# Scattering two edge tables with and without a bounds check on the indirect transfers

## The chip, the cores and the metric

The kernel runs on one core of a Trainium2 chip. The metric is the device time of one execution in microseconds. The kernel before takes 2523.29 us (median of 3 runs, 2522.48 to 2526.78).

## The reference

Two blocks of a network on 2500 nodes with 256 features, each added to its input.

- Graph attention: `q`, `k`, `v` are three 256x256 projections of the normalised `x` (4 heads of 64). For each of 42,500 listed edges `alpha = q[dst] . k[src] / 8`; a softmax over the edges of one `dst`; the weighted sum of `v[src]`; plus a skip projection, gelu and a layer norm.
- Experts: a second attention with 4 heads of 4 over 131,072 listed edges plus 2500 self-loops gives 4 scores for each node. The two best pick and weight two of four networks (256 to 512 to 256 with gelu).

```
alpha = jnp.einsum('ehc,ehc->eh', q[dst], k[src]) * scale
a = jnp.exp(alpha - m[dst]); a = a / (segment_sum(a, dst)[dst] + 1e-16)
agg = segment_sum(a[:, :, None] * v[src], dst)
```

An edge may be listed more than once, and then counts as often.

## The kernel before, in words

The kernel makes both attentions dense. For each block it keeps a table of 2500 x 2500 words in HBM, where word (dst, src) is the logarithm of how often the edge is listed, or -1e29 where it isn't. A row of scores plus a row of the table goes into the softmax.

How a table is made:

1. ScalarE's queue fills the table with -1e29 by one DMA (L762).
2. VectorE turns the edge list into keys (dst * 2500 + src), sorts them (L1021 and L1022, a network of compare steps), stores and reloads them through HBM so that equal keys can be counted (`relist`, L332), and writes the list of cells and of counts (`place`, L1111 to L1133). For a key that is listed several times one entry gets the count; the others are sent to junk cells behind the table, a cell of its own for each, so that no cell occurs twice. ScalarE takes the logarithm (L775).
3. GpSimd scatters the words: `scatter` (L450 to L461) issues one indirect transfer for each column of the lists, 128 words of 4 bytes each, one from each partition, to 128 cells of the table. Table a has 333 columns, table b 1024.

`scatter(ta)` runs first and `scatter(tb)` right behind it, on one engine, 1357 transfers in all. Four semaphores (lanes) take turns by groups of 16 transfers; before a lane is used again, GpSimd waits for the landing of its 16 transfers from 64 transfers earlier. SyncE waits for all transfers of a table (`wait_scattered`, L365) and then loads the table by pieces of 125 rows (L353). The first attention needs table a, the second table b. The second attention (L1305, L1314, L938, L707, L719) runs behind everything else; the network of the experts (L901, L1272) needs no table b and runs ahead of it.

Of the kernel before, what the change touches and what calls it, by code (L numbers as in the profile page):

```python
# [65 lines left out]
def build(nc, x, src_a, dst_a, Wq, bq, Wk, bk, Wv, bv, Wskip, bskip, gamma, beta, Wgat, att_src, att_dst,  # L66
          b_gat, g_gamma, g_beta, W1, b1, W2, b2, edge_index, out):
    ctx = ExitStack()
    with ctx:
# [363 lines left out]
        @block.gpsimd  # L433
        def _(pool):
            pool.iota(part_no[:], pattern=[[0, 1]], base=0, channel_multiplier=1).then_inc(const_ready, 1)
            pool.memset(keys_a[0], float(DUMMY)).then_inc(const_ready, 1)
            pool.memset(fill, FILL).then_inc(const_ready, 1)
            pool.memset(ident[:], 0.0).then_inc(const_ready, 1)
            pool.memset(eps[:], LN_EPS).then_inc(const_ready, 1)
            pool.memset(ones_row[:], 1.0).then_inc(const_ready, 1)  # L440
            pool.memset(ones_col[:], 1.0).then_inc(const_ready, 1)
            pool.memset(zeros[:], 0.0).then_inc(const_ready, 1)
            pool.memset(minus[:], -1.0).then_inc(const_ready, 1)
            pool.memset(tops_row[:], 0.0).then_inc(const_ready, 1)
            for t in (ta, tb):
                pool.iota(t["pos"], pattern=[[1, t["listed"]]], base=0, channel_multiplier=t["listed"],
                          allow_small_or_imprecise_dtypes=True).then_inc(const_ready, 1)
            pool.wait_ge(const_ready, 12)
            pool.affine_select(out=ident[:], in_=ident[:], compare_op=ALU.not_equal, fill=1.0, base=0,
                               pattern=[[-1, 128]], channel_multiplier=1).then_inc(const_ready, 1)  # L450

            def scatter(t):

                pool.wait_ge(t["celled"], 1)
                pool.wait_ge(t["valued"], 1)
                for k in range(t["listed"]):
                    turn, lane = divmod(k // GROUP, LANES)
                    if turn > 0 and k % GROUP == 0:
                        pool.wait_ge(t["scattered"][lane], 16 * GROUP * turn)
                    pool.indirect_dma_start(t["table"], bass.IndirectOffsetOnAxis(ap=t["cell"][:, k:k + 1], axis=0),  # L460
                                            t["value"][:, k:k + 1], None, bounds_check=t["cells"] - 1,  # L461
                                            oob_is_err=True).then_inc(t["scattered"][lane], 16)

            pool.wait_ge(ta["filled"], 16)
            scatter(ta)
            pool.wait_ge(tb["filled"], 16)
            pool.wait_ge(diag_stored, 16)
            scatter(tb)


# [961 lines left out]
```

## Time and profile before

| | |
|---|---|
| median of 3 runs | 2523.29 us (2522.48 to 2526.78) |
| the profiled execution, its own time | 2529.78 us |
| its span, first to last instruction | 2528.0 us |
| GpSimd busy | 1345.4 us, 53% of the span |
| mean granted TensorE clock | 0.818 |

How to read it: the span is the time from the first to the last instruction of the program; the 1.8 us between it and the execution's own time lie around it. An engine's busy time counts its own instructions. GpSimd's time in an indirect transfer ends before its words have landed; the landing is shown apart. "issue" is idle time of an engine for which the profile shows no wait. An engine with "q" behind its name (POOLq, SPq) is its sequencer, which hands the instructions to the engine.

### The profile page before, as it was taken

What the parts mean: (1) busy time and instruction counts of PE and PEld (TensorE: products, weight loads), DVE (VectorE), ACT (ScalarE), POOL (GpSimd) and SP (SyncE); (2) the same over time, 40 slices, a digit from 0 to 9 for tenths busy, and PEclk for the clock granted to TensorE, in tenths of its full rate; (3) what the DMA queues carried; (4) which work ended last, traced back from release to release, by engine and by line L of the source; (5) the groups of instructions that cost most, each with busy time, mean ns of one, the idle gap of its engine ahead of it and who ended that gap; (6) DMA issues with size and microseconds to landing.
All of it is one profiled execution on the core that took longest, in us unless ns stands there. A gap on an engine that the chain in (4) does not pass through costs nothing.

```text
span 2528.0 us, 35711 instructions
## 1 busy us (share of the span) xinstructions
PE 1538.5 (61%) x13007; PEld 1172.9 (46%) x13007; DVE 1266.5 (50%) x2150; ACT 1058.6 (42%) x1819; POOL 1345.4 (53%) x1374
## 2 busy tenths in 40 slices
PE   0017771000899999999989999000001888888881
PEld 0004540000567766666779999000001667666660
DVE  8979998000455555555521111000002888888867
ACT  0002220000477777777753333000001877777771
POOL 0017777777777777777777777777774000000000
PEclk9996665555899999999999999555555999989895
DMA  9894001001211111211133111000001212121135
GB/s 275 243 275 109 13 13 36 1 1 27 49 44 43 44 44 44 46 45 45 25 93 115 34 42 34 1 1 1 0 1 48 61 40 60 40 57 42 40 80 143
DMA packets 99807, 148.61 MB, mean 59 GB/s; under 512 B 53194, under 2 KB 67158, under 8 KB 94162
## 3 DMA queue, kind: packets, MB, share of 16 engines
q1 hardware_dynamic: 36218, 96.17, 13.9%
q10 hardware_dynamic: 20032, 50.00, 7.0%
q0 software_dynamic: 43424, 0.78, 1.3%
q8 instruction: 69, 1.13, 0.2%
q14 instruction: 64, 0.52, 0.1%
HBM read 80.05 MB, written 66.80 MB: 58 GB/s over the span
## 4 chain that ended last, share of the span: by engine, by line
POOL 52%; issue 21%; PE 13%; DVE 7%; ACT 3%; DMA 2%; POOLq 2%; SPq 0%; ACTq 0%; DVEq 0%
POOL table_b L460 39%; POOL table_a L460 13%; PE O L719 6%; PE TP L707 4%; PE S L707 3%; DVE spare L1021 2%; DVE spare L1022 2%; POOLq L460 2%; ACT PT L952 1%; ACT QK L938 1%; DVE VS L1403 1%; DVE QK L1403 1%; DMA counts<-order_a 0%; DMA order_a<-spare 0%; DVE spare L1026 0%
## 5 line engine op out<-in xcount | busy, mean ns | idle before, releaser
L460 POOL DMA_INDIRECT table_b<-value_b,cell_b x1024 | 1000.5, 977 | 312.0 <-issue 312.0
L460 POOL DMA_INDIRECT table_a<-value_a,cell_a x333 | 341.4, 1025 | 276.9 <-ACT value_a L775 175.8
L1314 DVE CUSTOM_DVE_ANT_0 QK<-QK,counts 125x2500 f32<-125x2500 f32 x80 | 217.5, 2755 | 359.0 <-DMA counts<-table_b 359.0
L707 PE MATMUL TP<-ident,QK 125*125 125x125 f32 x800 | 133.4, 312 | 415.0 <-ACT QK L938 415.0
L938 ACT ACTIVATE QK<-QK,nm 125x2500 f32<-125x2500 f32 x80 | 190.1, 2376 | 373.1 <-DVE nm L1314 373.1
L522 PE MATMUL S<-QK 64*125 64x500 f32 x800 | 207.4, 630 | 198.1 <-DVE tops L1157 198.0
L707 PEld LDWEIGHTS TP<-ident,QK 125*125 125x125 f32 x800 | 111.5, 214 | 435.6 <-issue 426.4
L1157 DVE CUSTOM_DVE_ANT_0 L<-S,counts 125x1000 f32<-125x1000 f32 (+1 forms) x120 | 121.2, 1025 | 329.6 <-DMA counts<-table_a 189.1
L817 ACT ACTIVATE PT<-TP 125x500 f32<-125x500 f32 x400 | 219.2, 584 | 155.9 <-PE TP L540 123.0
L719 PE MATMUL O<-PT,HV 125*4 125x125 f32 x3200 | 211.9, 279 | 10.4 <-ACT PT L952 10.4
L557 PE MATMUL O<-PT,VS 125*64 125x125 f32 x3200 | 212.1, 276 | 0.0
L557 PEld LDWEIGHTS O<-PT,VS 125*64 125x64 f32 x3200 | 169.7, 136 | 45.0 <-ACT PT L817 14.3
L1157 DVE CUSTOM_DVE_ANT_0 spare<-S,counts 125x1000 f32<-125x1000 f32 (+1 forms) x120 | 118.3, 1023 | 139.4 <-PE TP L540 90.3
L522 PEld LDWEIGHTS S<-QK 64*125 64x125 f32 x800 | 68.1, 189 | 258.2 <-DVE tops L1157 203.2
L827 ACT ACTIVATE L<-L,nm 125x2500 f32<-125x2500 f32 x40 | 95.1, 2379 | 198.9 <-DVE nm L1171 198.9
L901 ACT ACTIVATE PT<-S,b_sb 128x125 f32<-128x125 f32 x320 | 90.4, 367 | 179.5 <-PE S L654 178.2
L1021 DVE TENSOR_TENSOR spare<-spare 128x512 f32<-128x512 f32 (+1 forms) x283 | 160.5, 567 | 9.7
L719 PEld LDWEIGHTS O<-PT,HV 125*4 125x4 f32 x3200 | 135.8, 88 | 60.4 <-ACT PT L952 21.7
L1022 DVE TENSOR_TENSOR spare<-spare 128x512 f32<-128x512 f32 (+1 forms) x283 | 158.3, 560 | 0.0
L1272 DVE TENSOR_TENSOR counts<-S,QK 125x256 f32<-125x256 f32 x80 | 34.0, 425 | 246.7 <-PE S L665 246.7
L654 PEld LDWEIGHTS S<-VS,QK 128*128 128x128 f32 x1280 | 153.4, 193 | 3.2
L654 PE MATMUL S<-VS,QK 128*128 128x125 f32 x1280 | 153.8, 276 | 0.0
(191 smaller groups left out, 2324.3 us busy)
## 6 DMA issues: line engine op xcount, KB each, us to landing
table_a<-L ACTq DMA_DIRECT2D x1, 24414.1 KB, 121.7
table_b<-L ACTq DMA_DIRECT2D x1, 24414.1 KB, 224.1
counts<-table_a SPq DMA_DIRECT2D x20, 1093.8 KB
counts<-table_b SPq DMA_DIRECT2D x20, 1093.8 KB
table_b<-value_b,cell_b POOLq DMA_INDIRECT x1024
raw<-counts SPq DMA_DIRECT2D x20, 448.0 KB
table_a<-value_a,cell_a POOLq DMA_INDIRECT x333, 2.2
VS<-raw SPq DMA_DIRECT2D x10, 448.0 KB
```

Source lines behind the costliest of these rows:

```text
L460: pool.indirect_dma_start(t["table"], bass.IndirectOffsetOnAxis(ap=t["cell"][:, k:k + 1], axis=0), t["value"][:, k:k + 1], None, bounds_ch ...
L522: last = pe.matmul(S[0:T, 2 * i + s % 2, 0:SEG], qT[i * C:(i + 1) * C, p, t * T:(t + 1) * T], kT[i * C:(i + 1) * C, p, s * SEG:(s + 1) * S ...
L557: last = pe.matmul(O[i * C:(i + 1) * C, c:c + T], V[0:T, k, h * C:(h + 1) * C], PT[0:T, ring_of(p, s, i), j * T:(j + 1) * T], start=(k == ...
L654: last = pe.matmul(S[:, 1 + e % 2, f * T:(f + 1) * T], w1_sb[:, e, k, f * 128:(f + 1) * 128], xt_all[:, t, k, :], start=(k == 0), stop=(k ...
L707: last = pe.transpose(TB[ring_of(p, s, i)][0:T, j * T:(j + 1) * T], SC[2 * p + i][0:T, k * T:(k + 1) * T], ident[0:T, 0:T])
L719: last = pe.matmul(O[32 * i:32 * i + NEXP, (2 * odd + p) * T:(2 * odd + p + 1) * T], HV[0:T, k, h * NEXP:(h + 1) * NEXP], PT[0:T, ring_of( ...
L817: act.activation(PT[0:T, ring_of(p, s, i), :], TP[i][0:T, 0:SEG], ACT.Copy).then_inc(a["kept"], 1)
L938: act.activation(SC[h][0:T], SC[h][0:T], ACT.Exp, bias=nm[0:T, h:h + 1], scale=-1.0, accum_out=dens[0:T, t, h:h + 1]).then_inc(b["exp_done ...
L1021: v.tensor_tensor(dst_p[:, :, 0, :], src_p[:, :, 0, :], src_p[:, :, 1, :], ALU.min)
L1022: ordered(v.tensor_tensor(dst_p[:, :, 1, :], src_p[:, :, 0, :], src_p[:, :, 1, :], ALU.max))
L1157: v.tensor_tensor_reduce(out=LB4[h][0:T, c0:c1].rearrange("p (s n) -> p s n", n=SEG), in0=S[0:T, 2 * i:2 * i + len(segs), 0:SEG], in1=coun ...
L1314: v.tensor_tensor_reduce(out=e, in0=e, in1=counts[t % 2][0:T].rearrange("p (s n) -> p s n", s=NSEG), scale=-1.0, scalar=FLOOR, op0=ALU.add ...
```

## The change

The call that issues the transfer loses `bounds_check` and `oob_is_err`. Nothing else differs; the lists of cells, their order, the semaphores and their waits are the same. All cells of the lists lie inside the tables.

```
--- before.py
+++ after.py
@@ -458,8 +458,7 @@
                     if turn > 0 and k % GROUP == 0:
                         pool.wait_ge(t["scattered"][lane], 16 * GROUP * turn)
                     pool.indirect_dma_start(t["table"], bass.IndirectOffsetOnAxis(ap=t["cell"][:, k:k + 1], axis=0),
-                                            t["value"][:, k:k + 1], None, bounds_check=t["cells"] - 1,
-                                            oob_is_err=True).then_inc(t["scattered"][lane], 16)
+                                            t["value"][:, k:k + 1], None).then_inc(t["scattered"][lane], 16)
```

In the program before, a register move stands ahead of each of the 1357 transfers: it writes the bound (6,292,624 for table a, 6,381,072 for table b) into a register. The transfer's instruction names that register, and the record that belongs to it holds the table's size in bytes (25,524,292 for table b). In the program after, there is no register move, the instruction names no register, and the size in the record is zero. GpSimd's 1357 transfers stand in the same order; no instruction of another engine is changed. As a line is dropped, all lines of the kernel behind L460 have numbers one lower after.

## Rows read from the trace of the kernel before

**Rows 1.** The page's parts 1 and 4: GpSimd's busy time, the chain
```profile
PE 1538.5 (61%) x13007; PEld 1172.9 (46%) x13007; DVE 1266.5 (50%) x2150; ACT 1058.6 (42%) x1819; POOL 1345.4 (53%) x1374
...
POOL 52%; issue 21%; PE 13%; DVE 7%; ACT 3%; DMA 2%; POOLq 2%; SPq 0%; ACTq 0%; DVEq 0%
POOL table_b L460 39%; POOL table_a L460 13%; PE O L719 6%; PE TP L707 4%; PE S L707 3%; DVE spare L1021 2%; DVE spare L1022 2%; POOLq L460 2%; ACT PT L952 1%; ACT QK L938 1%; DVE VS L1403 1%; DVE QK L1403 1%; DMA counts<-order_a 0%; DMA order_a<-spare 0%; DVE spare L1026 0%
```

**Rows 2.** Waits, longest in total: engine, line, releaser, us in total, times, longest
```profile
DVE QK L1314 <- DMA counts<-table_b: 359.0, 1, 359.0
POOL table_b L460 <- issue: 312.0, 1024, 0.3
...
DVE L L1157 <- DMA counts<-table_a: 189.1, 1, 189.1
...
POOL table_a L460 <- ACT value_a L775: 175.8, 1, 175.8
...
POOL table_a L460 <- issue: 101.2, 332, 0.3
```

**Rows 3.** SyncE's own waits, same columns
```profile
SPq L365 <- DMA table_b<-value_b,cell_b: 370.2, 3, 329.5
...
SPq L365 <- DMA table_a<-value_a,cell_a: 200.1, 2, 142.8
```

**Rows 4.** Chain in order of time at the end of table b: start, us, what
```profile
1932.99 0.97 POOL table_b L460
1933.96 0.30 issue
1934.26 2.14 DMA table_b<-value_b,cell_b
1936.40 0.02 issue
1936.42 0.03 SPq L365
1936.44 0.03 issue
1936.47 0.30 SPq L353
1936.78 0.05 issue
1936.83 6.96 DMA counts<-table_b
1943.79 0.02 issue
1943.81 0.07 DVE QK L1314
```

**Rows 5.** GpSimd in order of time: start, us, what, idle before and releaser
```profile
621.71 0.97 POOL L460 DMA_INDIRECT table_a<-value_a,cell_a  x1 [0.30 <-issue]
622.99 0.97 POOL L460 DMA_INDIRECT table_b<-value_b,cell_b  x1 [0.30 <-issue]
624.26 0.97 POOL L460 DMA_INDIRECT table_b<-value_b,cell_b  x1 [0.30 <-issue]
```

**Rows 6.** Line L460, whole span: ns min/median/max, first and last start
```profile
L460 POOLq MOVE  x1357: 29/29/29, 179.3 to 1918.7; - x194
L460 POOL DMA_INDIRECT table_b<-value_b,cell_b x1024: 967/972/3156, 623.0 to 1934.3; - x171
L460 POOL DMA_INDIRECT table_a<-value_a,cell_a x333: 967/974/2203, 180.1 to 621.7; - x167
```

**Rows 7.** Line L460, window 0 to 190 us
```profile
L460 POOLq MOVE  x19: 29/29/29, 179.3 to 189.1; - x19
L460 POOL DMA_INDIRECT table_a<-value_a,cell_a x7: 972/1030/1543, 180.1 to 189.4; - x7
```

**Rows 8.** GpSimd in order of time, start of the program
```profile
2.27 0.09 POOL L441 MEMSET ones_col<- 128x1 f32 x1
2.31 0.10 POOL L442 MEMSET zeros<- 128x20 f32 x1
2.36 0.09 POOL L443 MEMSET minus<- 1x1 f32 x1
2.39 0.20 POOL L444 MEMSET tops_row<- 1x129 f32 x1
2.55 1.35 POOL L446 IOTA L<- 128x333 f32 x2
```

**Rows 9.** Groups of GpSimd's instructions, window 180 to 440 us: count, busy, mean ns
```profile
L460 POOL DMA_INDIRECT table_a<-value_a,cell_a x190 | 202.3, 1065 | 233.4 <-ACT value_a L775 175.8 <-issue 57.6
```

**Rows 10.** The same, window 440 to 1937 us
```profile
L460 POOL DMA_INDIRECT table_a<-value_a,cell_a x144 | 140.2, 974 | 43.9 <-issue 43.9
```

**Rows 11.** Engines by stretch: us, busy and count of PE, PEld, DVE, ACT, POOL; clock
```profile
180.00:440.00 260.00, 157.97 (x487) 100.80 (x488) 242.97 (x355) 54.82 (x159) 202.28 (x190) 0.64 0.20 50
440.00:623.00 183.00, 2.05 (x6) 0.34 (x2) 3.08 (x4) 2.43 (x2) 139.12 (x145) 0.51 0.02 1
623.00:1936.40 1313.40, 923.98 (x7673) 713.27 (x7673) 386.17 (x1006) 589.27 (x1068) 1000.49 (x1024) 0.85 0.15 37
1936.40:2528.00 591.60, 453.32 (x4840) 357.63 (x4840) 483.33 (x396) 407.90 (x584) 0.00 (x0) 0.87 0.25 65
```

## The prediction, made before the result was known

> **What bounds the kernel now.** I read the page's chain first [rows 1]: GpSimd's transfers at L460 hold 39% and 13% of the span, and most of the 21% "issue" is, as rows 2 show, the idle time between them. GpSimd is busy for only 53% of the span, less than TensorE, but by the chain it sets the end of the first three quarters. The waits tell why [rows 2]. VectorE waits 189.1 us in one piece for table a and 359.0 us in one piece for table b. GpSimd itself waits only once, 175.8 us for the first values; after that its idle time is 101.2 us in 332 pieces and 312.0 us in 1024 pieces of at most 0.3 us. SyncE has reached its wait for table b 329.5 us before it ends [rows 3]. So from 180.1 us, when the first transfer starts, to 1934.3 us, when the last one does, the time is 1357 transfers on one engine, back to back.
>
> At the end of table b the chain goes from the last transfer over its landing (2.14 us) and the load of 125 rows (6.96 us) to VectorE's first instruction of the second attention at 1943.81 us [rows 4]. What follows, 591.6 us from 1936.4 to the end [rows 11], uses nothing of GpSimd and doesn't change by itself; it starts earlier or later.
>
> The unit of the sum is thus the distance from one transfer's start to the next. For table b it is 622.99 to 1934.26 us in 1023 steps [rows 5, 4], or 1.282 us; the plain step is 1.27 to 1.28 us, of which 0.97 us is the instruction and 0.30 us the pause [rows 5]. For table a it is 180.1 to 623.0 us [rows 6] over 333 steps, 1.330 us. One nanosecond on each transfer is 1.36 us of the kernel, if nothing eats it. Nothing does: table a comes 189 us before VectorE would be the limit, table b 359 us. A whole 0.2 us off every transfer would take 67 us from table a and 271 us from both, inside these reserves. The same on the other side: any growth of the transfer goes to the end in full.
>
> **The change part by part.** First the 1357 register moves. Each takes 29 ns [rows 6], 39.4 us together, and it is tempting to book them as a gain. The rows say no. The last of them starts at 1918.7 us and the last transfer at 1934.3, so the sequencer is 15.6 us, some 12 transfers, ahead of the engine [rows 6]. At the start of the scatter it runs up that lead: 19 moves have started by 189.1 us, when 7 transfers have [rows 7]. In that stretch the moves are about (189.1 - 179.3) / 18 = 0.54 us apart, which is what the sequencer needs for one transfer with its move; the engine needs 1.28 us. The sequencer is thus more than twice as fast as what it feeds, and its work is covered by the engine's. I cost the moves at nothing. If that cover were gone they would be worth 39 us, no more. The pause of 0.30 us between two transfers isn't the sequencer's either, for the same reason: the next transfer is already queued. It belongs to GpSimd's own program.
>
> What is left is the check itself, inside the 1.28 us that GpSimd's own program takes for 128 cells. The trace doesn't show the check by itself; all 1357 transfers carry it. Bounds from the nearest rows:
>
> - From below: the check costs nothing, because it is made whether or not a bound is given, or beside other work.
> - A check made on many cells at once. GpSimd's own passes give its size [rows 8]: a memset of 128x20 starts 2.36 - 2.31 = 0.05 us before the next, one of 128x1 2.31 - 2.27 = 0.04 us. 19 more columns of 128 are thus some 10 ns (with the rounding of the rows, up to 20), and the smallest whole instruction about 40 ns. A compare and a choice on 128 cells are less than the second and nearer to the first. I estimate 15 ns for each transfer, the middle of 10 and 20.
> - A check made cell by cell. Two iotas of 333 and 1024 columns take 1.35 us together [rows 8], about 1.0 ns a column with their fixed part. 128 cells one after the other, at one such step for each, are at most 128 ns; with the memsets' slope of 0.8 ns (15 ns over 19 columns) 101 ns. I take 104 ns, near the slope, since the iotas' 1.0 ns holds a fixed part. Two steps for each cell would be 208 ns. It isn't excluded: 972 ns over 128 cells are 7.6 ns a cell, room for seven or more such steps, so much of the instruction may well be cell by cell.
> - Below nothing: a loss is not excluded, since the instruction without a bound may run through another piece of GpSimd's program, which no row shows.
>
> I take the 15 ns. The sum, on the profiled execution: 2529.8 - 1357 x 0.015 = 2529.8 - 20.4 = 2509.4 us. That execution is 6.5 us above the median of the runs, so the time is 2523.3 - 20.4 = 2503 us. Of the 20.4 us, 5.0 come from table a and 15.4 from table b. What is late next is the same thing, table b, by more than 300 us.
>
> A rule of the Trainium skill that speaks against a gain stands in "DMA: Bandwidth & Descriptors", section on the anatomy of one DMA on the gpsimd path: in the fixed 2 us of such a DMA the generation of descriptors is a small part, and many descriptors can be emitted before their incremental cost shows. By that rule the work per cell would be too small for a check to matter, and the sum would be 2523 us. The trace agrees on the landing (2.14 us [rows 4]) but not on what it means here: the engine is held for 0.97 us by each transfer, whatever the landing takes.
>
> A second rule, from "GPSIMD Engine Reference", section on elementwise cycle accounting: branching that depends on the data costs GpSimd about 12 cycles an element. An estimate from that page with its clock of 1.2 GHz would be 128 x 10 ns = 1.28 us for a check that branches for each cell. The instruction with its check takes 0.97 us [rows 5], so the trace excludes that price, and such a branch isn't what can be saved.
>
> **Contention.** While VectorE sorts (180 to 440 us, VectorE busy for 243 of 260 us [rows 11]) the transfers take 1065 ns in the mean [rows 9], after it 974 [rows 10]. That is 190 x 91 ns = 17 us in all, and the change doesn't remove it. A shorter transfer may be held up all the more there; should these 190 transfers lose their gain, it is 3 us of the 20.
>
> **The rivals.**
>
> *The check costs nothing on GpSimd.* For it: the length of the instruction is nearly constant, 967 to 972 ns [rows 6]; the test may be made anyway against a largest value. Against it: a change of 4 ns on each transfer would already show (1357 x 0.004 = 5.4 us), and few pieces of code that do less take the same time to 4 ns. The time is 2523 us.
>
> *The check is cell by cell.* For it: the 7.6 ns a cell. Against it: only that the rows can't tell such work from a fixed part, such as what is done for each queue. The time is 2523.3 - 1357 x 0.104 = 2523.3 - 141.1 = 2382 us; with two steps a cell 2241 us.
>
> *The path without a bound is longer.* This one makes the kernel slower. Its place is the 0.97 us at L460, its price unknown; the nearest row for a transfer with something more to do or to wait for is the 1065 ns against 974 [rows 9, 10], so up to 91 ns, or 2523.3 + 123.5 = 2647 us; half of it, 2585 us, is what I would expect of the case. It decides from 4 ns a transfer on. For it: nothing in the profile but that the instruction is a different one. Against it: less is asked of it.
>
> *The moves count after all.* If the 29 ns were on the path, 2523.3 - 39.4 = 2484 us. Rows 6 and 7 speak against it.
>
> *The change doesn't do what it says.* The moves are gone, the instruction names no register and its record no size, so GpSimd is told of no bound. What it does with that is the first rival.
>
> **How the numbers follow.** A check of many cells at once, about 15 ns (4 to 40): 0.31. Nothing: 0.27. Cell by cell (40 ns up): 0.24. Moves count: 0.03. Longer path: 0.15. A measurement of this kernel can tell about 0.2%, or 5 us, from no change. So faster by more than that 0.58, within it 0.27, slower 0.15. The likeliest case's own range is 2469 to 2518 us. The whole range goes down to 2340 us (135 ns a transfer, which takes in one step a cell and leaves out two, about 0.07) and up to 2532 us (the rest of the slower case, about 0.12, left out).
>
> **What would show it right or wrong.** L460's moves gone from the sequencer, and the pause of 0.30 us still there: if the pause falls by 29 ns or more, the reading of the sequencer's lead is wrong. The median of the transfer at 957 ns or so in place of 972: that is my term. At 972, the first rival; below 930, the second; above 976, the third. VectorE's waits for table a and b shorter by 5 and some 15 us. The stretch from the first load of table b to the end within 2 us of 591.6 us; if it moves by more, the gain or loss isn't all GpSimd's. The forecast is wrong if the step between two transfers isn't 10 to 25 ns shorter.

## The result and the profile after

The kernel after takes 2506.94 us (median of 4 runs, 2501.14 to 2516.9) against 2525.03 us of the kernel before (4 runs). The ratio is 0.9939 with a 95% interval from 0.9911 to 0.9967: 0.6% faster, by 8 to 22 us. The profiled execution of the kernel after is the slowest of its four, 2516.9 us with a span of 2515.1 us; before it was 2529.8 and 2528.0. (Where an experiment was timed, its ratio is to runs of the kernel before on the same chip.)

Line L460 of the kernel after over the whole span, the answer to [rows 6]. The columns are ns min/median/max, then the first and the last start in us.

```profile
L460 POOL DMA_INDIRECT table_b<-value_b,cell_b x1024: 954/958/2619, 619.4 to 1920.1; - x171
L460 POOL DMA_INDIRECT table_a<-value_a,cell_a x333: 954/961/2209, 180.6 to 618.1; - x167
```

There is no row for register moves any more. The typical transfer of table b takes 958 ns where it took 972; the minimum fell from 967 to 954. GpSimd in order of time shows that the pause is as it was, the answer to [rows 5]:

```profile
701.43 0.96 POOL L460 DMA_INDIRECT table_b<-value_b,cell_b  x1 [0.30 <-issue]
702.70 0.96 POOL L460 DMA_INDIRECT table_b<-value_b,cell_b  x1 [0.31 <-issue]
703.96 0.96 POOL L460 DMA_INDIRECT table_b<-value_b,cell_b  x1 [0.30 <-issue]
```

So the step is 1.26 to 1.27 us. The waits of the kernel after, the answer to [rows 2] (us in total, times, longest):

```profile
DVE QK L1313 <- DMA counts<-table_b: 348.8, 1, 348.8
POOL table_b L460 <- issue: 312.3, 1024, 0.3
...
DVE L L1156 <- DMA counts<-table_a: 184.5, 1, 184.5
```

VectorE's wait for table a is 4.6 us shorter, that for table b 10.2 us. The idle time between transfers hasn't changed. And the stretches, the answer to [rows 11] (us, busy time and count of PE, PEld, DVE, ACT, POOL; then clock, DMA share, GB/s):

```profile
180.00:440.00 260.00, 151.86 (x485) 96.67 (x487) 242.92 (x354) 55.24 (x160) 201.15 (x192) 0.66 0.20 51
440.00:619.40 179.40, 2.95 (x8) 0.68 (x4) 3.89 (x4) 2.43 (x2) 136.10 (x143) 0.50 0.02 1
619.40:1922.20 1302.80, 923.29 (x7673) 713.37 (x7673) 385.75 (x1006) 589.73 (x1068) 989.63 (x1024) 0.85 0.15 38
1922.20:2515.10 592.90, 454.75 (x4840) 358.55 (x4840) 483.34 (x396) 408.26 (x584) 0.00 (x0) 0.86 0.25 65
```

GpSimd is busy for 989.6 us with table b where it was 1000.5. What follows table b takes 592.9 us where it took 591.6. While VectorE sorts, 180 to 440 us, the mean transfer takes 1052 ns, the answer to [rows 9] (count, busy us, mean ns, idle before):

```profile
L460 POOL DMA_INDIRECT table_a<-value_a,cell_a x192 | 202.0, 1052 | 234.5 <-ACT value_a L774 176.3 <-issue 58.2
```

In sum: from the first to the last transfer it was 1934.3 - 180.1 = 1754.2 us, and is 1920.1 - 180.6 = 1739.5 us. That is 14.7 us less. 1357 transfers by 14 ns would be 19.0 us, so 4.3 us of the gain aren't there in this execution. They have a place. Line L460 from 700 to 1301 us, first of the kernel before:

```profile
L460 POOL DMA_INDIRECT table_b<-value_b,cell_b x471: 967/972/1152, 699.5 to 1300.1; - x157
```

then of the kernel after:

```profile
L460 POOL DMA_INDIRECT table_b<-value_b,cell_b x473: 954/958/1157, 700.2 to 1300.6; - x158
```

The longest are alike, but their number isn't. Before, 8 transfers of this stretch are over 1030 ns, after 30. Together these are longer than the median by 0.9 us before and by 4.5 us after. They come in pairs, mostly 25 transfers (31.9 us) after the last pair: at 741.91, 773.82, 805.69 and 837.60 us, and four transfers later at 747.15, 779.05 and 810.92. The timeline of the kernel after around one of them (start, us, engine, what):

```profile
740.65 0.96 POOL L460 DMA_INDIRECT table_b<-value_b,cell_b  x1 [0.30 <-issue]
...
741.35 0.43 DVE L1215 TENSOR_TENSOR yz<-yz,rows_ln 125x256 f32<-125x256 f32 x1
...
741.80 0.42 DVE L1216 TENSOR_TENSOR yz<-yz,rows_ln 125x256 f32<-125x256 f32 x1
...
741.91 1.15 POOL L460 DMA_INDIRECT table_b<-value_b,cell_b  x1 [0.30 <-issue]
```

The long transfer starts 0.11 us after the start of an operation of VectorE on two SBUF operands, one of the layer norm that the first attention does once per tile. Of the 30, 16 start in this way within the norm's operations at L1215 to L1217 and 14 within the scaling at L1229, all of them 0.10 to 0.22 us after the operation's start. Each is longer than the median by what was left of the operation when it started, less 0.12 to 0.14 us. In the lines shown, 0.31 us of the operation were left and the transfer is longer by 0.19 us. So it looks held until that operation ends. Of the 189 transfers of this stretch that start within L1156, an operation of 1.2 us that reads one operand from PSUM, the longest takes 967 ns. An operation on SBUF alone isn't enough either: two transfers start 0.18 us into the batch statistics at L1218 (0.43 us) and keep their length.

### The profile page after: what moved, and what is told of

Read it like the earlier page. It is cut to its first block, busy times and chain, and to the rows that moved or that the text cites. A ratio compares the mean times of both kernels' runs of the same rounds, so it can differ in the third digit from the quotient of the medians.

```text
span 2515.1 us, 34354 instructions
## 1 busy us (share of the span) xinstructions
PE 1533.8 (61%) x13007; PEld 1169.8 (47%) x13007; DVE 1266.3 (50%) x2150; ACT 1059.6 (42%) x1819; POOL 1330.4 (53%) x1374
## 4 chain that ended last, share of the span: by engine, by line
POOL 53%; issue 22%; PE 13%; DVE 8%; ACT 3%; DMA 2%; SPq 0%; POOLq 0%; ACTq 0%; DVEq 0%
POOL table_b L460 39%; POOL table_a L460 13%; PE O L718 6%; PE TP L706 4%; PE S L706 3%; DVE spare L1020 2%; DVE spare L1021 2%; ACT PT L951 1%; ACT QK L937 1%; DVE VS L1402 1%; DVE QK L1402 1%; DMA order_a<-spare 0%; DMA counts<-order_a 0%; DVE spare L1025 0%; DMA counts<-in_L_ffn_edge_index 0%
## 5 line engine op out<-in xcount | busy, mean ns | idle before, releaser
L460 POOL DMA_INDIRECT table_b<-value_b,cell_b x1024 | 989.7, 966 | 312.3 <-issue 312.3
L460 POOL DMA_INDIRECT table_a<-value_a,cell_a x333 | 337.2, 1013 | 277.5 <-ACT value_a L774 176.3
L1156 DVE CUSTOM_DVE_ANT_0 L<-S,counts 125x1000 f32<-125x1000 f32 (+1 forms) x120 | 121.2, 1025 | 325.1 <-DMA counts<-table_a 184.5
L718 PE MATMUL O<-PT,HV 125*4 125x125 f32 x3200 | 212.7, 280 | 10.4 <-ACT PT L951 10.4
L556 PEld LDWEIGHTS O<-PT,VS 125*64 125x64 f32 x3200 | 170.1, 137 | 45.1 <-ACT PT L816 14.3
L1156 DVE CUSTOM_DVE_ANT_0 spare<-S,counts 125x1000 f32<-125x1000 f32 (+1 forms) x120 | 118.3, 1023 | 138.3 <-PE TP L539 90.3
```

The source lines that it names most:

```text
L556: last = pe.matmul(O[i * C:(i + 1) * C, c:c + T], V[0:T, k, h * C:(h + 1) * C], PT[0:T, ring_of(p, s, i), j * T:(j + 1) * T], start=(k == ...
L718: last = pe.matmul(O[32 * i:32 * i + NEXP, (2 * odd + p) * T:(2 * odd + p + 1) * T], HV[0:T, k, h * NEXP:(h + 1) * NEXP], PT[0:T, ring_of( ...
L1156: v.tensor_tensor_reduce(out=LB4[h][0:T, c0:c1].rearrange("p (s n) -> p s n", n=SEG), in0=S[0:T, 2 * i:2 * i + len(segs), 0:SEG], in1=coun ...
```

## The experiments

### Is it the check or the moves?

**e1_moves.** The kernel after with the moves put back:

```
+                    pool.reg_mov(bound, t["cells"] - 1)
                     pool.indirect_dma_start(t["table"], ..., t["value"][:, k:k + 1], None)
```

> The kernel after, with a register move put back ahead of each of the 1357 transfers; the transfers carry no bound. Theory 'check in GpSimd's own program': the moves are hidden, so the median transfer stays at 958 ns, the pause at 0.30 us, and the time at that of the kernel after, about 2507 us. Rival 'the moves or the sequencer's work count': the transfer and the time go back to 972 ns and about 2525 us.

Nothing reads that register, and the trace has no moves: the compiler dropped them. So the run says nothing on them and is the kernel after a second time. As such it is of use: 2506.6 us (5 runs), ratio 0.992 (0.9891 to 0.9949), median transfer 958 ns.

**e2_shared.** The bound stays, the moves go:

```
+            bound = pool.alloc_register("bound")
...
+                pool.reg_mov(bound, t["cells"] - 1)      # once for each table
...
-                                            ... None, bounds_check=t["cells"] - 1,
+                                            ... None, bounds_check=bound,
```

> The kernel before, but with one register move for each table in place of one for each transfer; all 1357 transfers carry their bound. Theory 'check in GpSimd's own program': median transfer 972 ns and about 2525 us as before, although 1355 moves are gone. Rival 'the moves count': 958 ns and about 2507 us as after.

2526.2 us (10 runs), ratio 1.0008 (0.9991 to 1.0025). Its line L463, which is L460 of before:

```profile
L463 POOL DMA_INDIRECT table_b<-value_b,cell_b x1024: 968/975/2612, 622.7 to 1937.2; - x171
L463 POOL DMA_INDIRECT table_a<-value_a,cell_a x333: 968/976/2194, 179.5 to 621.4; - x167
```

1355 moves fewer, and nothing gained. The transfer with its bound takes 975 ns, 3 ns more than with a register of its own for each; why, was not followed up. The check is the cost, the moves aren't.

**e7_seq.** The test that e1_moves missed, with an instruction that the compiler must keep:

```
+                    pool.sem_inc(passed, 1)
                     pool.indirect_dma_start(t["table"], ..., t["value"][:, k:k + 1], None)
```

> The kernel after, with one more instruction of GpSimd's sequencer ahead of each of the 1357 transfers: it adds 1 to a semaphore that nobody waits for. It takes the place of the register moves of the run e1_moves, which the compiler had dropped as unused, so that e1_moves ran the kernel after once more. Theory 'the sequencer is ahead of the engine': the transfers stay at 958 ns, the pause at 0.30 us, the time at about 2507 us. Rival 'a sequencer instruction between two transfers counts': the pause grows by its length of some tens of ns, and the time by 1357 times that, 39 us or more at 29 ns.

2509.8 us (8 runs), ratio 0.9935 (0.9917 to 0.9953), as the kernel after. The added instructions at L460 and the transfers at L461:

```profile
L460 POOLq EVENT_SEMAPHORE  x1357: 17/17/43, 178.1 to 1905.1; - x194
```

```profile
L461 POOL DMA_INDIRECT table_b<-value_b,cell_b x1024: 954/959/3542, 618.5 to 1920.5; - x171
```

The last added instruction starts 15.4 us ahead of the last transfer, the same lead as the moves had [rows 6]. 1357 x 17 ns = 23 us of sequencer work are hidden in full.

### What in the check is it?

**e3_silent.** The bound without the error report:

```
-                                            oob_is_err=True).then_inc(t["scattered"][lane], 16)
+                                            oob_is_err=False).then_inc(t["scattered"][lane], 16)
```

> The kernel before, with the bound but without the error report (cells beyond the bound would be left out silently; there are none). Theory 'the 14 ns are the comparison with the bound': median transfer 972 ns. Rival 'the 14 ns are what the error report needs': 958 ns.

2525.5 us (one run), and the transfer of table b takes 973 ns:

```profile
L460 POOL DMA_INDIRECT table_b<-value_b,cell_b x1024: 967/973/2758, 622.6 to 1937.5; - x171
```

The report is free as long as there is nothing to report; the bound costs. What in the bound costs, the comparison itself or the reading and setting up of the bound, no run here tells apart.

**e4_b_unchecked.** The bound for table a alone:

```
+                    check = dict(bounds_check=t["cells"] - 1, oob_is_err=True) if t is ta else {}
-                                            t["value"][:, k:k + 1], None, bounds_check=..., oob_is_err=True)
+                                            t["value"][:, k:k + 1], None, **check)
```

> Table a with the bound, table b without. Theory 'a fixed price for each transfer': the transfers of table a keep 974 ns (plain ones 972), those of table b have 958; the stretch of table b is shorter by up to 1024 x 14 = 14 us than before, less what collisions with VectorE take. A rival by which the whole program is laid out or fetched otherwise would change both tables alike.

```profile
L461 POOL DMA_INDIRECT table_b<-value_b,cell_b x1024: 954/958/3177, 621.9 to 1922.7; - x171
L461 POOLq MOVE  x333: 29/29/29, 178.2 to 605.0; - x167
L461 POOL DMA_INDIRECT table_a<-value_a,cell_a x333: 967/974/2197, 179.1 to 620.6; - x167
```

Each table has the length of its own form in one and the same execution: 974 ns with, 958 without. So it isn't a change of the whole program that makes the difference. Table b takes 1922.7 - 621.9 = 1300.8 us, as in the kernel after (1920.1 - 619.4 = 1300.7), against 1311.3 before: 10.5 us less, short of the 14.3 by the same amount as there. The time was 2513.3 us (one run).

### Does the price go by cells?

Four kernels with 64 or 16 cells in each transfer, with the bound and without: **e5_p64_checked**, **e5_p64_unchecked**, **e5_p16_checked** and **e5_p16_unchecked**. The rest of the words is left out. The cut for 64 cells without the bound:

```
-  bass.IndirectOffsetOnAxis(ap=t["cell"][:, k:k + 1], axis=0), t["value"][:, k:k + 1], None
+  bass.IndirectOffsetOnAxis(ap=t["cell"][0:64, k:k + 1], axis=0), t["value"][0:64, k:k + 1], None
```

> As the kernel before, but each transfer takes the 64 cells of partitions 0 to 63 only (the other half of the words is left out, so both tables lack entries). If the check is made for each cell, its 14 ns halve to 7 (a difference to the partner run without the bound); if it is fixed, they stay. The transfer as a whole: 972 ns if its work is fixed, about 490 if it is all by cell.

> The partner of the run with 64 cells and the bound (half of the words left out). Theory 'a few passes over many cells at once': shorter than the checked one by 7 to 14 ns. Theory 'fixed price': by 14 ns. Theory 'cell by cell': by 7 ns.

> As the kernel before, with the 16 cells of partitions 0 to 15 only in each transfer (seven eighths of the words left out). If the check goes by cells, 1.75 ns of it are left; by groups of cells, one group's share; if fixed, 14 ns.

> The partner of the run with 16 cells and the bound (seven eighths of the words left out). Difference 14 ns if fixed, about 2 ns if by cell.

Line L460 of each, in this order:

```profile
L460 POOL DMA_INDIRECT table_b<-value_b,cell_b x1024: 901/905/3341, 607.5 to 1851.5; - x171
```

```profile
L460 POOL DMA_INDIRECT table_b<-value_b,cell_b x1024: 888/892/3475, 604.8 to 1838.2; - x171
```

```profile
L460 POOL DMA_INDIRECT table_b<-value_b,cell_b x1024: 855/859/3246, 599.7 to 1797.5; - x171
```

```profile
L460 POOL DMA_INDIRECT table_b<-value_b,cell_b x1024: 842/847/2764, 598.3 to 1786.1; - x171
```

| cells | with bound | without | the check |
|---|---|---|---|
| 128 | 972 ns | 958 ns | 14 ns |
| 64 | 905 ns | 892 ns | 13 ns |
| 16 | 859 ns | 847 ns | 12 ns |

From 16 to 128 cells the check grows by 2 ns: some 12 ns are fixed for a transfer, and the cell's share is about 0.02 ns. That refutes the cell by cell rival, and the cells' share is also smaller than I had thought for passes over many cells. The transfer itself is nearly fixed too: (972 - 859) / 112 = 1.0 ns a cell, and 843 ns that don't depend on the cells, with 305 ns of pause behind them. The times are 2430.0, 2423.8, 2388.6 and 2376.7 us, one run each, so their differences say little; from the first to the last transfer the pairs differ by 13.1 us at 64 cells and 11.4 us at 16.

### Where did the rest of the gain go?

**e6_narrow_unchecked** and **e6_narrow_checked.** The five operations of the norms cut from 256 to 8 columns, in the kernel after and in the kernel before:

```
-                link(v.tensor_tensor(z[0:T], z[0:T], rows_ln[0:T, 0], ALU.mult))
+                link(v.tensor_tensor(z[0:T, 0:8], z[0:T, 0:8], rows_ln[0:T, 0, 0:8], ALU.mult))
```

> The kernel after, with the five elementwise operations of VectorE in the first attention's layer norms cut from 256 to 8 columns (the norm's scale, shift and addition are left out for the other columns). In the profile after, 32 transfers between 700 and 1301 us are longer by 75 to 200 ns, nearly all with such an operation of about 0.42 us that started 100 to 190 ns before them. Theory 'those operations hold the transfers up': with operations of under 0.15 us these long transfers vanish, and the transfers of table b take 958 ns in the mean but for a few very long ones; first to last transfer is shorter by about 4 us than after. Rival 'long transfers come from the transfers' own queue or landing, every 25 transfers': they stay.

> The kernel before with the same cut to 8 columns. Theory: the plain length is 972 ns and few long transfers are left, so the stretch from the first to the last transfer of table b differs from the unchecked partner by the full 1024 x 14 = 14.3 us, where the two uncut kernels differ by only 10.6 us (1311.3 against 1300.7). Rival 'the missing part of the gain isn't collisions': the difference stays near 10.6 us.

Line L460 from 700 to 1301 us, without the bound and with it:

```profile
L460 POOL DMA_INDIRECT table_b<-value_b,cell_b x476: 954/958/971, 700.2 to 1299.9; - x159
```

```profile
L460 POOL DMA_INDIRECT table_b<-value_b,cell_b x472: 967/972/984, 699.5 to 1300.4; - x158
```

The maximum is 971 ns where it was 1157, and 984 where it was 1152: no long transfer is left in the stretch (the expectation counted 32 of them in the kernel after; over 1030 ns there are 30). The same over the whole span, without the bound and with it:

```profile
L460 POOL DMA_INDIRECT table_b<-value_b,cell_b x1024: 954/958/3112, 616.9 to 1913.5; - x171
```

```profile
L460 POOL DMA_INDIRECT table_b<-value_b,cell_b x1024: 967/972/2967, 622.9 to 1933.1; - x171
```

Table b now takes 1913.5 - 616.9 = 1296.6 us without the bound and 1933.1 - 622.9 = 1310.2 us with it. The difference is 13.6 us of the expected 14.3, against 10.6 for the uncut pair. The times are 2501.7 us (5 runs) and 2522.0 us (10 runs), ratios to before 0.9926 (0.9893 to 0.9959) and 1.0005 (0.9985 to 1.0025). So 3 of the 3.7 us that table b lacked in the profiled pair were collisions with the norms. The mean of a transfer of table b without the bound is 962.5 ns, not 958: four transfers near 1375 and 1573 us still take 1.6 to 3.1 us. Such very long ones stand in the kernel before as well (maximum 3156 ns [rows 6]), and what holds them up was not tried.

How large the loss is depends on the execution with the bound that one compares with. The kernel before has 8 long transfers in its trace, but e2_shared and e3_silent, which carry the bound too, have 16 and 17 in the same stretch. Of e3_silent:

```profile
L460 POOL DMA_INDIRECT table_b<-value_b,cell_b x469: 971/974/1198, 699.3 to 1299.8; - x157
```

Their table b takes 1314.5 and 1315.0 us, with plain transfers that are 3 and 1 ns longer than in before. So the kernel after is 14.3 us shorter than e3_silent there, and 10.6 us shorter than before. By themselves the long transfers of the stretch are longer than the median by 2.4 us in e3_silent, against 0.9 before and 4.5 after. The traces without a bound agree among themselves: 30, 29, 28 and 25 long transfers in after, e1_moves, e7_seq and e4_b_unchecked, and a table b of 1300.6 to 1302.0 us. Of the traces with 128 cells, each without the bound thus has more collisions than any with it, but the size of the loss, 3.7 us, hangs on one trace of the kernel before.

Why does a shorter transfer collide more often? A tile of the first attention takes 31.9 us. Before, 25 plain steps, of 1.276 us, are 31.9 us as well: the norm meets the 25th transfer after at nearly the same place each time, and in the trace before that was by luck mostly a harmless one. After, 25 plain steps are 31.6 us, so that the transfers slide against the tiles by 0.3 us each time, until one starts within the norm's operation. It is then held up by some 0.13 to 0.2 us, the one four later by 0.14 us, together the 0.3 us of the slide, and the next tile finds the same. For such tiles the whole gain of 25 x 14 ns = 0.35 us goes back into two holds. This reading fits the starts 31.9 us apart in the kernel after. The same row of distances, 4 transfers and 21 in turn, stands in e1_moves, e7_seq and e4_b_unchecked, and not in the traces with the bound. The other sizes show such a rhythm with other counts: without the bound and with 16 cells, long transfers (over the median by more than 58 ns) mostly come 28, 4 and 23 transfers apart, which is 55 for two tiles (63.8 us); 55 plain steps are 63.35 us, and the three holds add the other 0.45. That the holds vanish with the operations is shown; that the slide brings them about is argued from these numbers.

## Why the prediction was right

- **The bound.** It was GpSimd's row of transfers, as predicted: the saving there goes to the end, and what follows table b stayed within the 2 us that I allowed (591.6 to 592.9 us). That it stayed so near is chance: from run to run that part moves more than this. In the profiles of e1_moves and e7_seq it is some 584 to 585 us from the last transfer's start on, in the one of after 595.0 (2515.1 - 1920.1); the granted TensorE clock from the landing of table b on is 0.88 in these two and 0.86 in after. This can be part of why the four runs of the kernel after spread over 16 us.
- **The moves** cost nothing. Shown twice: taking away 1355 of them gains nothing (e2_shared), and adding 1357 other instructions of the sequencer, of 17 ns each, loses nothing (e7_seq). The rows that told it were the lead of 15.6 us and the 19 moves at 7 transfers [rows 6, 7].
- **The check.** The forecast was 15 ns a transfer, the runs show 14, and the median length that I named, 957 ns, was 958. The step from one transfer of table b to the next, which was to be 10 to 25 ns shorter, is 10.4 ns shorter in the mean of the profiled pair and 13 where no transfer is held. The 20.4 us of the sum stand against 18.1 us between the medians and 14.7 us from the first to the last transfer of the profiled pair; the interval of 8 to 22 us holds all three, so the time alone can't tell 14 ns from 12. The medians of the two cut kernels differ by 20.3 us, their stretches from the first to the last transfer by 19.3, where 1357 x 14 ns are 19.0.
- **How it came out.** The size was right, the picture behind it only in part, so there is luck in it. The range down to 2340 and up to 2532 us took in most rivals, no gain at all among them, and the case that came true had 0.31. I took the 15 ns from GpSimd's passes over columns, work that goes by cells in groups. It is almost all fixed: 12 of 14 ns are left at 16 cells. The 7.6 ns a cell, by which I gave the cell by cell rival 0.24, were a division that means nothing here; the real price of a cell is 1.0 ns, within a transfer of which 843 ns are fixed. That rival should have had less.
- **The two rules of the Trainium skill.** "DMA: Bandwidth & Descriptors", anatomy of one DMA, says that many descriptors can be emitted before their incremental cost shows. The runs with fewer cells agree: 112 more cells cost 113 ns of 972. The conclusion that I drew from it for this change, no gain, fails all the same: most of the check's price is paid once for a transfer, 12 of 14 ns, whatever the number of its cells. The rule on branches in "GPSIMD Engine Reference" was no price of this check either, which costs 14 ns and not 1.28 us.
- **Contention.** I expected the loss where VectorE sorts, up to 3 us in 190 transfers. There (180 to 440 us, as [rows 9]) the mean fell from 1065 to 1052 ns, nearly all of the gain. With 16 cells the loss that I feared is there: the first 190 transfers take 1021 ns in the mean with the bound and 1022 without, so the 12 ns of the check are lost. In the profiled pair the losses came in a stretch that I had taken for quiet: VectorE's wait for table b is shorter by 10.2 us, not by some 15, and table b itself by 10.6 us, not by 15.4. The step that held only in part is "nothing eats it": reserves on the other side of the wait don't guard against new collisions on the engine itself.

A rule in the Trainium skill bears on these collisions: "SBUF — State Buffer", section on its two separate sides, has VectorE and GpSimd share a pair of ports that one of them holds for a whole instruction, and names transfers issued from GpSimd as what then starves. The trace agrees in that the long transfers start within an operation on SBUF operands alone and that L1156 with its PSUM operand holds up none. The page restricts the hold by operations with two SBUF inputs to GpSimd operations that read SBUF; here such operations, L1215 to L1217, held up transfers. That needn't be against the page, since each transfer takes its cells from a list in SBUF. The trace doesn't show a hold for the whole instruction: only transfers that start in its first 0.23 us are long.

## What to carry to other kernels

Where one engine's row of equal instructions sets the time, count them: 14 ns that nobody would look for are 0.6% here, while 39 us of sequencer instructions beside them are worth nothing, which the lead of the sequencer over its engine tells in advance. To price work inside an instruction, change its size before dividing its time by it: a scatter of 128 cells takes 1.28 us from start to start and one of 16 cells 1.16, so the number of transfers counts and hardly anything in them. And a gain on an engine that another one can hold up is paid out only as far as the new rhythm doesn't run into the other's; one trace of each kernel can mislead on how much that is.

## What was not expected of the hardware

- An indirect transfer's time hardly depends on its cells: 859 ns at 16, 905 at 64, 972 at 128, always with a pause of 0.30 us behind it.
- The bound costs 12 to 14 ns a transfer, its error report nothing (973 against 972 ns).
- An operation of VectorE can hold up a transfer until it ends. In the eleven traces with the norms at full width, 215 transfers of table b between 700 and 1301 us are over their median by more than 58 ns. All start 0.05 to 0.23 us into one of five operations of the norms, of 0.40 to 0.43 us each, and are longer by what was left of it less 0.11 to 0.14 us.
- While VectorE sorts, a transfer's length isn't its own: the first 190 transfers take 1045 ns in the mean with 128 cells and no bound (1052 over the 192 of the window from 180 to 440 us, the 191st of which takes 2.2 us), and still 1022 ns with 16 cells, where the plain lengths are 958 and 847.
